# Re-placing a fold pair and the row maxima in a four-layer batch pipeline on one core

### Which function is being tuned?

```python
# layer 0: scores from tanh; each token pools the tokens that its batch's type lets it see
scores = einsum('bsa,a->bs', tanh(einsum('bsd,da->bsa', x, W1) + b1), v)
p = softmax(where(mask[type], scores[:, None, :], -1e30))
x = x + einsum('bjl,bld->bjd', p, x) / cnt
# layer 1: a linear layer whose weights are picked per batch
x = x + einsum('bti,bio->bto', x, W[cat]) + b[cat][:, None, :]
# layer 2: feed-forward 256 -> 1024 -> 256 with a common and a per-batch LoRA (alpha 2)
hidden = relu(x @ wi.T + 2 * x @ Ac.T @ Bc.T + 2 * x @ Ae[e].T @ Be[e].T)
x = x + hidden @ wo.T + 2 * hidden @ Ac2.T @ Bc2.T + 2 * hidden @ Ae2[e].T @ Be2[e].T
# layer 3: Laplacians along features and tokens plus z_R * y * (1 - y), reflected ends
x = x + zX * lap_features(x) + zY * lap_tokens(x) + zR * x * (1 - x)
```

### What was edited?

On TensorE the fold pair FOLDS[0], FOLDS[1] of the next batch goes from behind `output(b, 2)` to behind `output(b, 1)`, and `spread_maxima` from the end of step 0 into step 1, behind `output(1, 0)`; in step 1 the carry sums and logits of batch 2 follow it, behind the fold pair. ScalarE and VectorE get the matching order: the spread's exponentials and `spread_in` are in step 1, `add_w(n, 0)` and `add_w(n, 1)` stand ahead of `split_p`, and of the second group's maxima `scan_before` stands ahead of `split_hidden(0, 2)`, the join behind `split_x1(1)` and the block maxima behind `split_hidden(0, 7)`. `round_carry` and `exps` of step 0 stand ahead of `split_w(0, 6)`. GpSimd's list and all instructions themselves are the same.

```diff
# TensorE
-                carry_sums(n, slot)
-                logits(n)
+                second = isinstance(b, int) and b == 1
+                if not second:
+                    carry_sums(n, slot)
+                    logits(n)
                 if first:
                     hidden(b, 2)
                     fold(b, FOLDS[6])
...
                     output(b, 0)
-                    output(b, 1)
                 else:
                     output(b, 0)
+                    if second:
+                        spread_maxima()
                     hidden(b, 2)
-                    output(b, 1)
+                output(b, 1)
+                fold(n, FOLDS[0])
+                fold(n, FOLDS[1])
+                if second:
+                    carry_sums(n, slot)
+                    logits(n)
+                if not first:
                     hidden(b, 3)
                 output(b, 2)
-                fold(n, FOLDS[0])
-                fold(n, FOLDS[1])
                 hidden(b, 4)
...
                 output(b, 7)
-                if first:
-                    spread_maxima()
# ScalarE
                     copy_rows()
-                if isinstance(b, int) and b == 1:
-                    round_coef(1)
+                    round_carry(n)
+                    exps(n)
+                    relu_hidden(b, 2)
                 split_w(b, 6)
                 split_w(b, 7)
...
-                relu_hidden(b, 2)
+                if isinstance(b, int) and b == 1:
+                    spread_coef(1)
+                    spread_e(n)
                 if not first:
+                    relu_hidden(b, 2)
+                    if isinstance(b, int) and b == 1:
+                        round_coef(1)
                     linear(b - 1)
-                round_carry(n)
-                exps(n)
+                    round_carry(n)
+                    exps(n)
                 relu_hidden(b, 3)
...
                 split_w(n, 5)
-                if first:
-                    spread_coef(1)
-                    spread_e(n + 1)
# VectorE
                 first = isinstance(b, int) and b == 0
+                second = isinstance(b, int) and b == 1
+                if first:
+                    fill_rows(m3)
                 split_hidden(b, 0)
...
                     split_lora(n, 0)
-                    fill_rows(m3)
                 add_w(b, 6)
                 add_w(b, 7)
...
-                if isinstance(b, int) and b == 1:
+                if first:
+                    scan_before(1)
+                if second:
+                    spread_in(1)
+                split_hidden(b, 2)
+                add_w(n, 0)
+                if second:
                     split_coef(1)
-                split_hidden(b, 2)
-                split_carry(n)
+                    add_w(n, 1)
+                    split_carry(n)
+                else:
+                    split_carry(n)
+                    add_w(n, 1)
                 split_p(n)
                 split_hidden(b, 3)
-                add_w(n, 0)
-                add_w(n, 1)
                 split_lora(n, 1)
                 split_hidden(b, 4)
                 finish_x1(n, 0)
                 add_w(n, 2)
                 add_w(n, 3)
                 if first:
-                    scan_before(1)
-                split_hidden(b, 5)
-                finish_x1(n, 1)
-                if first:
+                    finish_x1(n, 1)
+                    split_hidden(b, 5)
                     scan_behind(1)
-                    join_maxima(1)
-                    block_maxima(1)
                 else:
+                    split_hidden(b, 5)
+                    finish_x1(n, 1)
                     quadratic(b - 1)
                 split_hidden(b, 6)
                 split_x1(n)
+                if first:
+                    join_maxima(1)
                 split_hidden(b, 7)
-                if not first:
+                if first:
+                    block_maxima(1)
+                else:
                     finish_out(b - 1)
                 split_x2(n)
                 add_w(n, 4)
                 add_w(n, 5)
                 finish_x3(b)
-                if first:
-                    spread_in(1)
```

### What does the profiler show before the change?

One profiled execution on the slowest core, in us unless ns is written; L12 is line 12 of the kernel. 1 busy time (PEld: TensorE's weight loads), 2 busy tenths in 40 slices (PEclk: granted clock), 3 DMA queues, 4 the chain that ended last, 5 costly groups with the idle time before them and its releaser, 6 DMA issues.

```text
span 294.2 us, 4999 instructions
## 1 busy us (share of the span) xinstructions
PE 279.8 (95%) x1365; PEld 214.9 (73%) x1365; DVE 219.7 (75%) x357; ACT 170.9 (58%) x300; POOL 190.3 (65%) x159
## 2 busy tenths in 40 slices
PE   8988998997998999999999999999999999999995
PEld 3436576775786887788788878787878877888772
DVE  1759846994669796888778795979597968874565
ACT  2266676552775657755693569457765676455212
POOL 1414295558369945995499738993699459935802
PEclk9999999997999999999999999999999999999999
DMA  7999420150121413061216031412223130012012
GB/s 251 239 414 375 118 46 3 24 136 0 45 64 48 115 74 96 12 163 68 75 38 160 0 137 41 108 52 107 72 70 91 74 107 0 0 75 71 0 71 74
DMA packets 15687, 27.32 MB, mean 93 GB/s; under 512 B 4676, under 2 KB 9284, under 8 KB 15414
## 3 DMA queue, kind: packets, MB, share of 16 engines
q1 hardware_dynamic: 14804, 26.82, 30.6%
q10 hardware_dynamic: 866, 0.29, 0.4%
HBM read 19.23 MB, written 4.19 MB: 80 GB/s over the span
## 4 chain that ended last, share of the span: by engine, by line
PE 71%; DVE 13%; issue 8%; ACT 6%; DVEq 0%; ACTq 0%
PE rb L334 8%; PE rb L336 7%; PE rb L335 7%; PE ob L334 7%; PE ob L335 7%; PE ob L336 7%; PE xb L334 4%; PE xb L335 3%; PE xb L336 3%; DVE la L1009 3%; DVE lb L1009 3%; DVE w_sum L1032 3%; PE tb L491 3%; PE tb L457 2%; PE ob L546 2%
## 5 line engine op out<-in xcount | busy, mean ns | idle before, releaser
L1038 DVE SCALAR_TENSOR_TENSOR hid_lo<-rb,hid_hi 128x512 fp32r<-128x512 f32 x64 | 43.9, 685 | 33.3 <-ACT hid_hi L733 33.2
L1210 POOL TENSOR_TENSOR wo_lo<-w_sum,wo_hi 128x512 fp32r<-128x512 f32 x32 | 41.8, 1326 | 35.6 <-ACT wo_hi L740 35.6
L733 ACT ACTIVATE hid_hi<-rb 128x512 fp32r<-128x512 f32 x64 | 38.0, 594 | 45.0 <-PE rb L336 45.0
L1210 POOL TENSOR_TENSOR wi_lo<-w_sum,wi_hi 128x512 fp32r<-128x512 f32 x32 | 41.2, 1308 | 33.3 <-ACT wi_hi L740 33.3
L334 PE MATMUL ob<-hid_hi,wo_hi 128*128 128x512 f32 x128 | 52.1, 407 | 1.2 <-DVE hid_lo L1038 1.0
L334 PE MATMUL rb<-x_hi,wi_hi 128*128 128x512 f32 x128 | 50.6, 395 | 0.0
L335 PE MATMUL ob<-hid_lo,wo_hi 128*128 128x512 f32 x128 | 50.1, 392 | 0.0
L336 PE MATMUL ob<-hid_hi,wo_lo 128*128 128x512 f32 x128 | 50.0, 391 | 0.0
L336 PE MATMUL rb<-x_hi,wi_lo 128*128 128x512 f32 x128 | 49.9, 390 | 0.0
L335 PE MATMUL rb<-x_lo,wi_hi 128*128 128x512 f32 x128 | 49.9, 390 | 0.0
L334 PEld LDWEIGHTS ob<-hid_hi,wo_hi 128*128 128x128 f32 x128 | 24.1, 188 | 7.3 <-issue 2.6
(11 more groups left out here) (169 smaller groups left out, 570.3 us busy)
## 6 DMA issues: line engine op xcount, KB each, us to landing
scratch<-xT_dram SPq DMA_DIRECT2D x8, 512.0 KB, 8.5
xn<-xn_dram SPq DMA_DIRECT2D x8, 512.0 KB, 5.6
out_dram<-scratch SPq DMA_DIRECT2D x7, 512.0 KB, 2.6
x_next<-x SPq DMA_DIRECT2D x14, 224.0 KB, 2.5
la_raw<-la_expert_dram SPq DMA_DIRECT2D x8, 320.0 KB, 4.2
lb_raw<-lb_expert_dram SPq DMA_DIRECT2D x8, 320.0 KB, 5.0
wc_raw<-wc_dram SPq DMA_DIRECT2D x8, 256.0 KB, 2.6
wi<-wi_dram SPq DMA_DIRECT2D x1, 1024.0 KB, 10.8
```

The lines of the kernel that those rows point to most:

```text
L733: act.activation(hid_hi[:, k % 2, :], rb[k % 2][:, :], ACT.Relu).then_inc(s["hid_hi_done"], 1)
L1038: v.scalar_tensor_tensor(out=hid_lo[:, k % 2, :], in0=rb[k % 2][:, :], scalar=0.0, in1=hid_hi[:, k % 2, :].bitcast(F32), op0=ALU.max, op1= ...
L1210: pool.tensor_tensor(wfold(FOLDS[i], "lo"), w_sum[:, i % WS, :], wfold(FOLDS[i], "hi").bitcast(F32), ALU.subtract).then_inc(s["w_lo_done"], 1)
```

### How fast was the old version?

| | us |
|---|---|
| median of 3 runs | 297.35 |
| lowest, highest | 295.93, 298.4 |
| the profiled execution, its time | 296.04 |
| the profiled execution, its span | 294.2 |

### Did it help?

The edit saved 1.5% of the run time.

| | before | after |
|---|---|---|
| median, us | 297.45 (4 runs, 295.93 to 298.4) | 293.69 (4 runs, 290.9 to 293.81) |
| profiled execution: time, span | 296.04, 294.2 | 293.73, 291.9 |
| mean granted TensorE clock in it | 0.993 | 0.986 |

The ratio is 0.985 with a 95% interval of 0.980 to 0.989: 3.76 us less in the medians.

The account below looks back on a forecast made before the run. TensorE, busy for 95% of the span, was taken as the bound. Savings of 2.3 + 1.6, 2.2 and 0.3 us sum to 6.4, less 0.6 in step 1: net 5.8 us, so 291.5 us, range 289.0 to 295.5.

Parts of the forecast that it names:

- The 2.3 us wait ahead of layer1 goes: Step 0: with scan, join and block maxima no longer ahead of split_x1, TensorE's 2.29 us wait at layer1 disappears.
- The half-rate matmuls behind it go, 1.6 us: Step 0, after the layer1 wait: some eight multiplications every 0.43 instead of 0.23 us return to full rate, saving 1.6 us.
- The earlier fold pair saves 2.2 of the 3.4 us: Second LoRA fold pair: earlier w_sum additions let the LoRA split start sooner, saving 2.2 of 3.4 us waited for `lb`.
- The wait of 1.0 us for `hid_lo` shrinks by 0.3 us: One output group: 0.3 of its 1.0 us wait for `hid_lo` is saved, since a scan now stands there.
- Step 1 pays 0.6 us in a new wait for the moved spread: Step 1: TensorE now depends on spread, e_in, exponentials, carry sums and logits; 0.6 us allowed for a new wait.
- The way to the other side: Additions ahead of split_p cost 1.28 us in six later steps, the spread 2 us in step 1: about 300.7 us.
- A listed wait costs its listed time: Implicit in the sum: waits read from the trace counted at their listed length, such as 2.3 us at layer1.

### Why was the prediction right in direction and too high in size?

The forecast was 291.5 us, 5.8 us less; measured were 293.69 us, 3.76 us less. **The main cause is that TensorE's stalls in step 0 are gone, the largest of them the one that was expected: layer1 no longer waits 2.3 us for the split of x1, ahead of which VectorE's scan, join and block maxima stood.** With both kernels started alike (eight more filler matmuls ahead of the first logits, each step counted from its first hidden group) the change shortens step 0 from 37.90 to 33.28 us and lengthens step 1 by 0.77 us; the later steps are the same to 0.1 us. Of the 4.62 us in step 0, 2.5 are at layer1, 1.1 at the third output group and 0.8 at the second fold pair; 0.2 are matmuls that only moved into step 1. With the fold pair and its two additions put back, 4.17 of the 4.62 us stay. With only the join and the block maxima put ahead again, 1.53 us of the wait at layer1 come back, but step 1 becomes 1.0 us shorter, so putting these off is worth 0.7 us net, and 3.3 of the 3.9 us that the change saves from step 0 on remain. What the scan's and ScalarE's new places are worth each, no run shows. Point by point:

- *The 2.3 us wait ahead of layer1 goes.* Right: none is left, and 2.5 us go at this place.
- *The half-rate matmuls behind it go, 1.6 us.* This step failed as put: I had tied them to the wait. In the kernel before with the eight more fillers the same wait of 2.26 us was followed by matmuls at full rate, and the half-rate stretch stood in the start; waits of 2.0 us (only the fold pair moved) and 1.53 us (join and block maxima ahead again) were not followed by one either. The kernel before shows it in step 0 in one profile (39.41 against 37.90 us) and not in the other, so the term is worth something between 0 and 1.5 us, by execution.
- *The earlier fold pair saves 2.2 of the 3.4 us that the second fold pair waits for `lb`.* This step failed. Listed were 3.6 us before and 2.3 after from equal starts; the whole difference is in steps 0 and 1, nothing in the later steps, and with the fold pair put back the wait was 1.8 us: not the earlier pair shortened it. (`la` and `lb` are the additions on VectorE that the pair needs.) In the later steps `la` does start 0.9 us earlier against GpSimd's sum of neighbouring tokens, but that sum holds it: it took 2.45 instead of 1.56 us and ended 1.08 us after that sum in both kernels. With that sum cut to a quarter `la` took 1.58 us, the waits were gone, steps 2 to 6 were 3.3 us shorter in the profile and step 1 0.9 us; the kernel took 288.39 instead of 292.51 us, on another chip. I had read VectorE's start and not what ends its instruction.
- *The wait of 1.0 us for `hid_lo` shrinks by 0.3 us.* Too low: it is gone, and 1.1 us with it. ScalarE now does the third relu ahead of two weight splits, not behind them, and the fold pair stands between the two output groups; with only the pair moved 0.5 us of the wait stayed, with only the pair put back 0.3 us.
- *Step 1 pays 0.6 us in a new wait for the moved spread.* Too low: the new stalls ahead of its pooling blocks are about 1.2 us, of which the listed wait for `e` (the exponentials that the carry sums need) is 0.7 us. They come from the same move, as the block maxima are now later: with join and block maxima ahead again the wait for `e` was gone and step 1 took 31.98 instead of 33.00 us. Net of the moved matmuls (0.2 us more) and a shorter wait at the second fold pair (0.6 less) the step is 0.77 us longer.
- *The way to the other side: the two additions hold the pooling blocks by 1.28 us in each later step.* This did not happen: steps 2 to 6 took 155.45 against 155.49 us.
- *A listed wait costs its listed time.* It cost more. With the short sum a wait of 0.34 us went from each later step and 0.66 us were saved. In step 0 the three listed waits are 2.3 + 1.0 + 0.5 = 3.8 us, and 4.4 us went. That made up for part of the terms that failed: by luck the forecast came nearer than its terms.

The late start in the changed kernel's profile (39.50 against 36.56 us) is not shown to be a cost of the change: with the fillers both kernels began step 0 at 37.7 us, and the fourth run, at granted clock 1.000, took 290.9 us where the three at 0.986 to 0.988 took 293.6 to 293.8. At equal granted clock the gain is about the same: later runs of the kernel before took 297.27 us in the median at 0.987 to 0.988 and 294.3 and 294.8 us at 1.000, so 3.5 and 3.7 us. Which start a run gets was not settled; no profile of the kernel before with a start as late was taken.

### What carries over to other kernels?

When the bounding engine is 95% busy, cut the traces at the same instruction of every step and compare lengths: here the whole gain lies in one step out of eight and its price in the next, and neither the busy shares nor the total show that. Before an instruction is moved forward, look at what ends it, not only at what starts it: an addition on VectorE that begins 0.9 us sooner but stands beside the same long GpSimd instruction ends no sooner. And work put off past one critical point may be waited for at the next: the join's later place gave 1.75 us and took 1.0 back one step on.

### What did the runs show of the hardware?

- A VectorE instruction whose two tensors both lie in SBUF was held until a GpSimd instruction beside it ended: `la` took 1.56 and 2.45 us, each time ending 1.08 us after GpSimd's, and 1.27 us with none beside it; the first instruction of the first join took 1.50 instead of 0.69 us and the second one of the later join 2.78 instead of 0.75 us beside `h_lo`, both ending 0.55 us after it. The Trainium skill, page "SBUF — State Buffer", section "Who interferes with whom", says the same: such an instruction "contends with a GpSimd instruction that reads SBUF", over ports that only one of the two can hold at a time. The trace agrees, with the 1.08 us above.
- The same wait of TensorE, 2.29 and 2.26 us at the same place, was once followed by eight matmuls at the lower of its two clock levels (0.43 us apart instead of 0.23) and once by none. In the second case a half-rate stretch stood in the start. After waits of 2.0 and 1.53 us at that place, in two other kernels, none followed either. What decides it, these runs do not show.
- A short stall cost TensorE more than its listed wait: at the second fold pair of the later steps 0.61 us for 0.35 us listed (from the last pooling matmul over an output group and the pair to the next hidden group 2.59 us with the wait, 1.98 without). Part of it can be read in the changed kernel: the last matmul ahead of the fold pair begins at 183.14 us and the pair at 183.87, 0.73 us later, where matmuls otherwise follow each other in 0.23, that is 0.50 us of stall. The pair's four matmuls then took 0.57 instead of 0.47 us.
